# Rotating layer 0's queries by four DMAs in place of a matmul

## The edit

The rotation is a permutation of rows (d with d+32 in each head of 64) and a sign. The matmul with a signed permutation is dropped for the queries; SyncE issues four DMAs from SBUF to SBUF, each of 32 rows of 512 bf16, that write the permuted rows to a new buffer `qs`. The sign moves to the sine table; the keys' rotation stays a matmul, with a permutation without sign. VectorE's first rope product reads `qs` in place of the PSUM bank, and the next query projection waits for the cast (`c_qev`) in place of the finished rope (`c_qr`). Unit 8 is no longer placed.

```diff
+                    self.qs = a32t[:, 576:832].bitcast(BF16)
...
-                    at = {1: (0, 1), 3: (2,), 4: (3,), 5: (4,), 6: (5,), 7: (6,), 8: (7,), 9: (9,), 10: (8,),
+                    at = {1: (0, 1), 3: (2,), 4: (3,), 5: (4,), 6: (5,), 7: (6,), 8: (7,), 9: (9,),
                           11: (10, 11), 12: (12,), 13: (13,), 14: (14, 15), 15: (16,)}
...
             for qi in range(1, 32):
+                if L == 0 and qi == 1:
+                    q_rot(q, a, 2)
                 q_oturn(q, a, qi - 1)
                 if qi >= 10 and qi % 2 == 0:
                     q_out(q, a, (qi - 10) // 2)
+                if L == 0 and qi + 2 < 32:
+                    q_rot(q, a, qi + 2)
                 if L == 0 and qi >= 11 and qi % 2:
                     q_turn1(q, (qi - 11) // 2)
...
+        def q_rot(q, a, qi):
+
+            q.wait_ge(c_qev, qi + 1)
+            if qi:
+                q.wait_ge(c_qr[0], qi)
+            for r in range(0, 128, 32):
+                q.dma_start(out=a.qs[r:r + 32, :], in_=a16t[r ^ 32:(r ^ 32) + 32, a.qt:a.qt + TC]).then_inc(c_qrot, 16)
...
             q_experts(q)
+            q_rot(q, atts[0], 0)
+            q_rot(q, atts[0], 1)
             q_att(q, atts[0])
...
-                if n in (28, 30):
-                    t_qrot(t, atts[0], (n - 28) // 2)
...
                 t.wait_ge(c_qw[L][wp], 16 * (qi // 2 + 1))
-                if qi and not (L and qi < 2):
+                if L == 0 and qi:
+                    t.wait_ge(c_qev, qi)
+                if L and qi >= 2:
                     t.wait_ge(c_qr[L], qi)
...
-        def t_qrot(t, a, qi):
-
-            t.wait_ge(c_qev, qi + 1)
-            t.matmul(pb6[:, :], cst16[:, B_R2T:B_R2T + 128], a16t[:, a.qt:a.qt + TC],
-                     start=True, stop=True).then_inc(c_qrot, 1)
...
-            elif u == 8:
-                if qi + 2 < 32:
-                    t_qrot(t, a, qi + 2)
...
             if L == 0:
-                if qi:
-                    v.wait_ge(c_qrot, qi)
                 v.tensor_copy(a16t[:, a.qt:a.qt + TC], pb6[:, :]).then_inc(c_qev, 1)
                 if qi >= 13 and qi % 2:
                     v_apply1(v, (qi - 13) // 2)
-                v.wait_ge(c_qrot, qi + 1)
+                v.wait_ge(c_qrot, 64 * (qi + 1))
...
-                v_rope(v, pb6[:, :], a16t[:, a.qt:a.qt + TC], a16t[:, c0:c0 + TC], a16t[:, c0 + T:c0 + T + TC],
+                v_rope(v, a.qs, a16t[:, a.qt:a.qt + TC], a16t[:, c0:c0 + TC], a16t[:, c0 + T:c0 + T + TC],
...
-            R2[s * 64 + d, s * 64 + d + 32] = -1.0
+            R2[s * 64 + d, s * 64 + d + 32] = 1.0
             R2[s * 64 + d + 32, s * 64 + d] = 1.0
...
-        cs[s * 64:(s + 1) * 64, T:] = sin_t.T
+        cs[s * 64:s * 64 + 32, T:] = -sin_t.T[:32]
+        cs[s * 64 + 32:(s + 1) * 64, T:] = sin_t.T[32:]
```

## The computation

```
def _rotate_half(x):
    h = x.shape[-1] // 2
    return jnp.concatenate([-x[..., h:], x[..., :h]], axis=-1)

Q = (x @ Wq).reshape(B, N, 16, 64);  K, V = (x @ Wk), (x @ Wv), 4 heads of 64
Q = Q * cos + _rotate_half(Q) * sin          # K the same
out = softmax(Q @ K.T / 8) @ V               # no mask in layer 0
out = out @ Wo
```

## Baseline

| | |
|---|---|
| time, median of 3 runs (lowest to highest) | 2258.95 us (2227.04 to 2322.42) |
| the profiled execution, its own time | 2232.03 us |
| its span on the slowest core | 2230.5 us |
| TensorE matmul busy | 2113.3 us (95%) |
| ScalarE busy | 1097.5 us (49%) |
| VectorE busy | 734.4 us (33%) |
| exp of both attentions, x832 | 739.8 us, mean 1005 ns |

### Its profile

The page is one execution under the profiler, slowest core; times in us unless marked ns, Lnnn a source line. Parts: engine busy times, 40 slices in busy tenths (PEclk is TensorE's granted clock), DMA queues, the critical chain, the costliest instruction groups (busy, mean ns, idle before and its releaser), DMA issues.

```text
span 2230.5 us, 45262 instructions; the slowest of 8 cores (2196.8 to 2230.5 us)
## 1 busy us (share of the span) xinstructions
PE 2113.3 (95%) x16070; PEld 1062.1 (48%) x16070; DVE 734.4 (33%) x1367; ACT 1097.5 (49%) x1436; POOL 515.8 (23%) x697
## 2 busy tenths in 40 slices
PE   6999999999996989999999999999999999889998
PEld 3445455454542345555555544444444444445554
DVE  5693333333330122244344343100211044343334
ACT  5423333343331189999999811111111100679995
POOL 4333445444436500000000011100110000321111
PEclk9999999999998999999999999999999999999999
DMA  9127566665466521122224235400220031333321
GB/s 293 39 81 227 198 187 217 199 208 166 129 212 188 151 82 25 35 70 73 72 75 91 68 109 152 141 19 24 88 78 20 1 104 52 70 103 91 108 63 65
DMA packets 132917, 243.92 MB, mean 109 GB/s; under 512 B 78880, under 2 KB 78912, under 8 KB 127584
## 3 DMA queue, kind: packets, MB, share of 16 engines
q0 software_dynamic: 50752, 151.03, 21.9%
q1 hardware_dynamic: 81952, 90.00, 13.4%
HBM read 378.80 MB, written 41.68 MB: 189 GB/s over the span
## 4 chain that ended last, share of the span: by engine, by line
PE 64%; ACT 21%; issue 6%; DVE 3%; another core or an unknown queue 2%; DMA 2%; DVEq 1%; ACTq 0%; POOL 0%; SPq 0%; POOLq 0%
ACT a16t L1236 20%; PE pst L878 7%; PE pst L882 7%; PE pst L749 6%; PE pb L784 6%; PE pst L759 5%; PE pb L900 4%; PE pav L900 4%; PE pst L1034 3%; PE pav L1056 3%; PE pb L988 3%; PE pb L969 2%; PE pst L957 2%; PE pb L1008 2%
## 5 line engine op out<-in xcount | busy, mean ns | idle before, releaser
L1236 ACT ACTIVATE a16t<-pst 128x1024 bf16<-128x1024 f32 (+1 forms) x832 | 739.8, 1005 | 54.4 <-PE pst L1036 46.6
L1034 PE MATMUL pst<-a16t 64*128 64x512 bf16 (+1 forms) x832 | 301.6, 368 | 39.9 <-ACT a16t L1236 36.3
L1036 PE MATMUL pst<-a16t 64*128 64x512 bf16 (+1 forms) x832 | 307.7, 375 | 0.0
L1056 PEld LDWEIGHTS pav<-a16t 128*128 128x128 bf16 x5504 | 246.8, 97 | 101.4 <-issue 30.6
L1056 PE MATMUL pav<-a16t 128*128 128x65 bf16 x5504 | 276.6, 193 | 0.2 <-DVE a32t L1593 0.2
L1215 ACT ACTIVATE a32t<-pst 128x512 f32<-128x512 f32 x96 | 57.3, 597 | 283.8 <-PE pst L878 283.8
L878 PE MATMUL pst<-xn_sb,a16t 128*128 128x512 bf16 x768 | 181.4, 379 | 1.7 <-DMA a32t<-l_u 1.7
L1524 DVE TENSOR_TENSOR a16t<-a32t,pst 128x512 bf16<-128x512 f32 x96 | 66.0, 688 | 336.2 <-PE pst L882 334.9
L988 PE MATMUL pb<-xn_sb,a16t 128*128 128x512 bf16 x496 | 162.8, 387 | 0.1
L1008 PE MATMUL pb<-a16t 128*128 128x512 bf16 x400 | 131.8, 385 | 4.5 <-issue 2.5
L473 POOL DMA_DIRECT2D a16t<-l_wq x64 | 35.2, 551 | 410.5 <-PE pb L988 349.2
(11 more groups left out here) (202 smaller groups left out, 3000.5 us busy)
## 6 DMA issues: line engine op xcount, KB each, us to landing
y_d<-g_sb SPq DMA_DIRECT2D x79, 256.0 KB
a16t<-l_wq POOLq DMA_DIRECT2D x64, 256.0 KB, 2.9
a16t<-l_g POOLq DMA_DIRECT2D x48, 256.0 KB, 3.0
a32t<-x_in SPq DMA_DIRECT2D x22, 512.0 KB, 4.6
x_res<-a32t SPq DMA_DIRECT2D x16, 512.0 KB, 2.9
a16t<-l_u POOLq DMA_DIRECT2D x32, 256.0 KB, 3.3
a16t<-l_d SPq DMA_DIRECT2D x24, 256.0 KB, 2.9
a32t<-x_res SPq DMA_DIRECT2D x12, 512.0 KB, 4.4
```

Source lines behind the costliest of these rows:

```text
L1034: t.matmul(ps[:, f:512], a16t[0:64, k0:k0 + 128], a16t[0:64, q0 + f:q0 + TC], start=True, stop=True)
L1036: m = t.matmul(ps[:, 512 + f:1024], a16t[64:128, k0:k0 + 128], a16t[64:128, q0 + f:q0 + TC], start=True, stop=True)
L1056: m = t.matmul(pav[:, o0:o0 + 65], a16t[:, p0:p0 + 128], a.vt[kc][:, v0:v0 + 65], start=(kc == 0 and b % 2 == 0 and h == 0), stop=(kc == n ...
L1236: s.activation(a16t[:, pt:pt + 2 * TC].rearrange("p (h w) -> p h w", w=TC)[:, :, f:TC], pst[i % 2][:, 0:1024].rearrange("p (h w) -> p h w" ...
```

## Measured

Change in run time: +1.2%.

The changed kernel takes 2259.34 us (median of 6 runs, lowest 2248.0); the kernel before, timed beside it, 2226.99 us (6 runs, lowest 2224.71). The ratio is 1.0122, 95% interval 1.0095 to 1.0149: slower by about 27 us. The interval excludes no change, and the whole of it is under 2%. The profiled execution spans 2246.5 us on its slowest core, 2230.5 before.

A forecast was written before the change was run, and what follows sets the result against it. The prediction took ScalarE's exp to bound layer 0's attention, with TensorE almost as full. About 5 us lost and 2 gained made +3 us; with earlier times spread from 2227 to 2322 us, it named 2250 us, range 2226 to 2292.

The forecast's parts named there:

- the ceiling of 5 us in the whole stage: Layer 0's attention: ScalarE idles 0.52 us in 50, some 5 us over 480, the most that removing 30 matmuls can bring.
- the term for the loss: VectorE's longer wait in ten even steps, 10 to 28: 2.3 us hidden, 0.1 to 1.1 us each shows, net 5 us.
- the second score buffer: Layer 0's attention: expected to hide part of the 1 to 11 us lost in even steps, leaving 5 us.
- Early and odd steps: Odd steps have layer-1 normalization between cast and rope, early ones no statistics; both were said to hide the wait.
- the +3 of the sum: Whole kernel: about 5 us lost on VectorE's wait, 2 us gained from removed matmuls, +3 us net.
- The strong version of the other side: DMAs queue behind weight loads 8 us or more, stalling 32 pairs about 2 us each: 2315 us; over 2% slower, chance 0.07.

## Looking back

### Why the change costs 1.2%, and where the prediction was right and wrong

**The main cause.** VectorE, which works in order, waits about 4.0 us for the four copies where it had waited about 1.1 us for the rotation matmul, and frees the output accumulator of the finished step too late. TensorE cannot write the next step's first output, and ScalarE, which sets the pace with the exp, runs out of scores and has holes, idle stretches between two exps: 19.6 us of them in layer 0's attention on the profiled core against 1.3 before. That stage took 499.1 us there against 479.8; over the eight cores it lost 19.3 to 31.9 us, in the mean 23.2 of the 27 us. With the kernel before kept whole and only the wait for four otherwise unused copies added, ratio 1.0129 came back (stage 499.8 us); with the same copies not waited for it was 1.0019 (479.1 us); with the copies kept and the rope moved behind the next normalization, 0.9955 (477.8 us).

**Right: what bounds the stage, and what the matmuls are worth.** The forecast took ScalarE as the pace and gave the removed matmuls about 2 us, 1 of them in the stage. Without matmuls or copies, the swap of rows left out, the stage took 477.8 us against 479.8, a gain of 2.0 us (1.5 in the mean of the eight cores); the ceiling of 5 us in the whole stage held. The time of the whole kernel did not show it, with a ratio of 1.0037 (0.9983 to 1.0092).

**Right: the way of the loss.** The forecast named VectorE's order: in the ten even steps from 10 to 28 layer 1's statistics follow the rope, and the reciprocal that frees the output accumulator comes behind them. It counted what a longer wait can hide there: the old wait of 1.08 us, the 2.04 us for which the reciprocal was idle, and 0.25 us up to the next matmuls into the accumulator. The last term is 0.17 us, as the read of the output ends at 1199.62 + 0.69 = 1200.31 and the matmuls start at 1200.48:

```profile
1199.62 0.69 DVE L1593 TENSOR_TENSOR a32t<-pav,a32t 128x512 bf16<-128x512 f32 x1
```

So 1.08 + 2.04 + 0.17 = 3.29 us of wait are free, and the runs put the threshold near it. With four DMAs these steps waited 3.88 us or more and each had a hole; in nine of the ten the wait less the hole was 3.25 to 3.42 us (2.96 in the tenth, where the reciprocal came 0.35 us later behind the rope than in the others). With one DMA in place of four (the rows then copied without the swap), eight of the ten waited 2.8 to 3.5 us and seven of them left no hole, one 0.43 us; the two that waited 3.76 and 3.96 us left holes of 0.34 and 0.65 us. With the statistics moved ahead of the wait, 13.3 us came back.

**Wrong: the size, about 5 us lost and 2 gained for 19.3 us more in the stage.** The step that failed is the term for the loss: 0.1 to 1.1 us in each of ten even steps, 1 to 11 us in all, less what the second score buffer hides, 5 us. Those ten steps lost 13.9 us, 1.39 us each. Three early steps lost 2.9 us more and one odd step 1.0 us; the last 1.8 of the 19.6 us lie at the start of the stage, where the kernel before had its 1.3. Four things were wrong in the term:

- The wait. It was estimated at 2.4 to 3.4 us over the old one. The waits in these steps were 3.88 to 5.74 us, which is 2.8 to 4.7 over 1.08. Four issues in a row took 2.36 to 3.23 us of SyncE's queue, and a copy landed 1.8 to 4.0 us after its issue. A copy of 32 KB took 2.3 us at the median, hardly less than the transpose of 128 KB with 2.4: a small transfer was no cheap one. The Trainium skill, in DMA: Bandwidth & Descriptors, "Rules for kernel authors", says to coalesce small transfers, as those under 64 KB pay mostly overhead; the trace agrees, with one DMA of 128 KB landing after 3.1 us, and a mean wait 1.0 us shorter than with four of 32 KB.
- The score buffer hid next to nothing. A wait of 4.00 us is 0.71 us over the free 3.29, and the hole of that step was 0.58 us. What passed the slack came through nearly whole: the ten waits are 44.7 us in sum, 11.8 us over ten times 3.29, and with the 2.0 us of the last point here they make up the 13.9.
- Early and odd steps were called safe and were not. Early steps, without statistics, have a free wait of some 1.0 + 3.5 + 0.17 = 4.7 us by the same sum (before, the rope waited 1.0 us there and the reciprocal 3.5), and waits of 5.41, 5.70 and 5.92 us left holes of 0.58, 1.16 and 1.19 us. In an odd step, with the normalization between cast and rope, a wait of 5.07 us left a hole of 1.04 us.
- TensorE's clock was lower after some stalls. After TensorE had idled 2.50 us, its granted clock was 0.57 over 4 us, the lower of its two levels, 1.2 GHz of 2.4, for most of that stretch; exps that should have followed each other had holes of 0.31, 0.50 and 0.22 us behind the one of 2.33. After an idle of 1.77 us two more holes of 0.49 and 0.50 us came from 1181 us on, with a clock of 0.58. These five holes are 2.0 of the 13.9 us. The forecast had no such term.

**The forecast time.** 2250 us with a range of 2226 to 2292 holds the measured 2259.34, and "within 2%" is what came. But the change is +27 us and not the +3 of the sum, and the base failed too: the likeliest time was set by the spread of three runs of the kernel before (2227 to 2322 us), 9 us under their median of 2258.95, so that it reads as a gain where the sum says a loss. Six runs of that kernel have a median of 2226.99 us. That 2250 us came near was luck, a base some 20 us too high beside a loss some 24 us too small. The strong version of the other side, 8 us of queueing behind the weight loads in every step, did not occur: the longest wait was 5.9 us on the profiled core and 7.3 us on any core.

**Traffic and queue order.** They cost nothing measurable by themselves: the kernel before with the 128 added copies and their issues took 1.0019 times its time (0.9986 to 1.0053), and its exp waited 0.7 us for scores. The loss does not come with the matmul's removal either: it came back with the matmul in place, and was absent with neither matmul nor copies. Left open is why single copies take so much longer than others.

### What to carry to other kernels

When an operation off the critical path is exchanged for a DMA, compute the free wait of the in-order engine that must take its result (here the old wait plus the idle time up to its next deadline, about 3.3 us), and set it against the issues ahead of the last DMA plus that DMA's landing, with the slowest landing and not the median. If it doesn't fit, the remedy is order, not speed: wait for the copy after the next deadline, as moving the rope did. The Trainium skill says the same in DMA: Bandwidth & Descriptors, "Rules for kernel authors", to issue early, compute, and wait on the semaphore late; here that order brought the stage from 499.1 to 477.8 us, and the holes from 19.6 to 0.9 us.

### What the runs showed of the hardware

- Issues of small DMAs from one queue add up: four of 32 KB took 2.36 to 3.23 us (507 to 1417 ns for one, 575 at the median), while one of 128 rows took 0.48 us.
- The landing of a 32 KB copy inside SBUF varied from 1.8 to 4.0 us on the profiled core, with a median of 2.3, and reached 6.3 us on another core of the same execution. What makes single ones slow was not tried.
- A short stall of a nearly full TensorE could be followed by a lower clock, and its length alone did not decide it: on the profiled core idles of 2.50 and 1.77 us were followed by granted clocks of 0.57 and 0.58 over 4 us, one of 1.62 us by 1.00. On core 6 of the same execution an idle of 2.66 us was followed by 1.00 (first row) and one of 1.53 us by 0.61 (second row):

```profile
1004.00:1008.00 4.00, 4.00 (x53) 2.25 (x51) 0.57 (x1) 3.90 (x5) 0.00 (x0) 1.00 0.16 33
1135.00:1139.00 4.00, 4.00 (x34) 1.92 (x33) 0.53 (x1) 2.92 (x3) 0.00 (x0) 0.61 0.18 37
```

- Reading the rope's first factor from SBUF (bf16) in place of PSUM (f32) changed nothing: 0.69 us for 128x512 both ways.
